# One-pass SiLU on ScalarE outside a score loop, and a last unit's maxima spread by TensorE

### What does this kernel compute?

```python
# layer 0
xn = layernorm(x)
scores = (q @ k.T + relative_position(q)) / sqrt(8)        # 16 heads of 8
local = softmax(scores) @ v
sigma = elu(q) + 1
out = (gate * local + (1 - gate) * (sigma @ M) / (sigma @ z)) @ Wo.T + bo
f = sum_e w_e * ((silu(xn @ ew1[e]) * (xn @ ew2[e])) @ ew3[e]) + shared   # 8 experts, top 2
x = x + out * silu(f)
# layer 1
xn = layernorm(x)
s = attention(xn)          # causal, amplitude and phase, softplus, tanh, cos, sin
for e in range(8):         # top 2
    h = silu(xs @ w1[e].T + b1[e])
    y += (h @ w2[e].T + b2[e]) * (xs @ w3[e].T + b3[e]) * mask[e]
z = (silu(xn @ sw1.T) * (xn @ sw2.T)) @ sw3.T
x = x + s * silu(y + z)
```

### Which lines change?

Outside layer 0's score loop ScalarE takes SiLU as one activation function (`ACT.Silu`): in all steps of the first batch's FFN, in the tail steps of the others, on the sum of the FFN, in the second half of layer 1's shared FFN, and in layer 1's experts, where VectorE's product goes and the result has two buffers. Inside the loop the tanh form stays. The loop keeps FFN steps 0 to 7; steps 8 and 9 go to the tail. The experts start at every fourth slot. Exp of the sigma term moves behind head 0 of layer 1, and its sum on GpSimd to the end of layer 1. In the last unit of layer 0 VectorE writes the maxima times a 32 by 32 identity, TensorE multiplies that by ones, which puts every maximum on all partitions in PSUM, and VectorE subtracts them from all four tiles; the drain's slots for it and for the mix are set anew.

```diff
+def silu_at_once(c, s):
+    return c == 0 or s >= TAIL_STEPS
...
-AT_MIX = 39
+AT_SPREAD, AT_LAST = 33, 36
+AT_MIX = 42
-FFN_AT = {**LOOP_AT, 35: 8, 37: 9}
+FFN_AT = LOOP_AT
-EXPERT_AT = {e: (a, a + 1, a + 2, a + 6, a + 6) for e, a in enumerate((0, 6, 11, 17, 22, 28, 33, 39))}
+EXPERT_AT = {e: (a, a + 1, a + 4, a + 4) for e, a in enumerate(range(0, 32, 4))}
...
-        HE = HH[:, 0, 1, :]
+        HE = (HH[:, 0, 1, :], AA[:, :])
...
+            def spread_last_max(b):
+                pe.wait_ge(m2_ready, due(m2_ready, b))
+                pe.wait_ge(sc_copied, due(sc_copied, b))
+                for a in range(2):
+                    last = mm(bank(B_S + 1 + a), ONE[:, :], MB[0:H * G2, 1, a * S:(a + 1) * S], start=True, stop=True)
+                last.then_inc(mt_ps, 1)
...
+            def ffn_act(c, s):
                 act.wait_ge(hu_ps, due(hu_ps, c, s + 1))
+                if silu_at_once(c, s):
+                    if c and s == TAIL_STEPS:
+                        act.wait_ge(hh_ready, due(hh_ready, c, s))
+                    elif s >= 2:
+                        act.wait_ge(hh_ready, due(hh_ready, c, s - 1))
+                    A((TH0, AA0)[s % 2], bank(ffn_banks(c, s)[0]), ACT.Silu).then_inc(th_ready, 1)
+                else:
+                    act.wait_ge(hh_ready, due(hh_ready, c, s) if s else due(hh_ready, c - 1))
+                    A(TH0, bank(ffn_banks(c, s)[0]), ACT.Tanh, scale=0.5).then_inc(th_ready, 1)
...
                 def expert_act(e):
-                    act.wait_ge(hu1_ps, due(hu1_ps, b, 3 + e))
+                    act.wait_ge(eh_ps, due(eh_ps, b, e + 1))
                     if e == 0:
                         act.wait_ge(h1_r, due(h1_r, b))
-                    else:
-                        act.wait_ge(sig1_r, due(sig1_r, b, e))
-                    A(TH[:, :], bank(B_H), ACT.Tanh, scale=0.5, bias=hb1[:, e:e + 1]).then_inc(th1_r, 1)
-                    act.wait_ge(th1_r, due(th1_r, b, 3 + e))
-                    if e:
-                        act.wait_ge(he_r, due(he_r, b, e))
-                    A(AA[:, :], TH[:, :], ACT.Identity, scale=0.5, bias=halfc).then_inc(sig1_r, 1)
+                        act.wait_ge(fo1_ps, due(fo1_ps, b, 1))
+                    elif e >= 2:
+                        act.wait_ge(fo1_ps, due(fo1_ps, b, e))
+                    A(HE[e % 2], bank(B_H), ACT.Silu, bias=w("b1", e, 1)).then_inc(he_r, 1)
+                    act.wait_ge(hu1_ps, due(hu1_ps, b, 3 + e))
                     if e >= 2:
                         act.wait_ge(y_c, due(y_c, b, e - 1))
-                    elif e == 0:
-                        act.wait_ge(fo1_ps, due(fo1_ps, b, 1))
                     A(C3[e % 2], bank(B_U), ACT.Identity, bias=w("b3", e, 1)).then_inc(c3_r, 1)
...
             def ffn_hh(c, s):
                 e, fi = s // 2, s % 2
                 dve.wait_ge(th_ready, due(th_ready, c, s + 1))
-                link(V.scalar_tensor_tensor(out=AA0, in0=TH0, scalar=1.0, in1=bank(ffn_banks(c, s)[0]), op0=ALU.add, op1=ALU.mult))
+                if silu_at_once(c, s):
+                    act_of_h = (TH0, AA0)[s % 2]
+                else:
+                    act_of_h = AA0
+                    link(V.scalar_tensor_tensor(out=AA0, in0=TH0, scalar=1.0, in1=bank(ffn_banks(c, s)[0]), op0=ALU.add, op1=ALU.mult))
...
+                            if v == NU - 1:
+                                dve.wait_ge(m2_ready, due(m2_ready, b, NU))
+                                dve.wait_ge(sub_pool, due(sub_pool, b, (T - 1) * (NU - 2)))
+                                dve.wait_ge(sub_dve, due(sub_dve, b, NU - 2))
+                                V.tensor_tensor(MB[0:H * G2, 1, :].rearrange("c (k i) -> c k i", i=NQ),
+                                                M2[:, None, :].to_broadcast([H * G2, H * G2, NQ]),
+                                                w("ident")[0:H * G2, 0:H * G2, None].to_broadcast([H * G2, H * G2, NQ]),
+                                                ALU.mult).then_inc(m2_ready, 1)
+                        if v == NU - 1:
+                            if i == AT_LAST:
+                                dve.wait_ge(mt_ps, due(mt_ps, b))
+                                for kb in range(T):
+                                    tile = region((T * v + kb) % RING * TILE, TILE)
+                                    V.tensor_tensor(tile, tile, PS[:, B_S + 1:B_S + 3, :].rearrange("p a n -> p (a n)"),
+                                                    ALU.subtract).then_inc(sub_dve, 1)
...
-                tanh1(1)
                 for n, t in enumerate(ORDER1):
                     act.wait_ge(cs_r, due(cs_r, b, n + 1))
                     A(PARTS1[:, t, 0, :, :], CS4[:, t, :, :], ACT.Copy).then_inc(hi1_r, 1)
                 for n, t in enumerate(ORDER1):
                     act.wait_ge(rest1_r, due(rest1_r, b, n + 1))
                     A(PARTS1[:, t, 1, :, :], R4[:, t, :, :], ACT.Copy).then_inc(mid1_r, 1)
+                shared1(1)
...
-                def expert_h(e):
-                    dve.wait_ge(sig1_r, due(sig1_r, b, e + 1))
-                    dve.wait_ge(fo1_ps, due(fo1_ps, b, e + 1))
-                    V.scalar_tensor_tensor(out=HE, in0=bank(B_H), scalar=w("b1", e, 1), in1=AA[:, :],
-                                           op0=ALU.add, op1=ALU.mult).then_inc(he_r, 1)
```

More of the change, by code:

```diff
@@ L177, in program @@
         NM = sb("NM", [H * T // 2, P])
-        NR = sb("NR", [H * T // 2, P])
+        NR = R1[0:H * T // 2, :, :].rearrange("p t c -> p (t c)")
         NMP = sb("NMP", [H * T // 2, 2, 3, P], BF16)
@@ L184, in program @@
         GBV = sb("GBV", [P, D])
+        ONE = sb("ONE", [H * G2, P])
         IDB = sb("IDB", [P, P], BF16)
@@ L193, in program @@
         cols = sb("cols", [P, 8])
-        gate_e, gate_s, gate, omg, epsc, qbias, halfc = (cols[:, i:i + 1] for i in range(7))
+        gate_e, gate_s, gate, omg, epsc, qbias = (cols[:, i:i + 1] for i in range(6))
         LG, EQ, KEY, OH1, OH2, WM = (sb(f"rt{i}", [P, T, E]) for i in range(6))
@@ L286, in program @@
         fo_ps, fo_used = (sem(n, E + 1) for n in ("ffn_psum", "ffn_added"))
-        ga_tanh, ga_ready = (sem(n) for n in ("silu_tanh0", "silu0"))
+        ga_ready = sem("silu0")
         sc_ps, sc_copied = (sem(n, G2 * SLOTS0) for n in ("scores_psum", "scores_copied"))
         red_done, p_ready, pv_done = (sem(n, SLOTS0) for n in ("maxed", "probs", "pv"))
[L291 to L295, removed]
+        m1_ready, ctx_ready = (sem(n, NU) for n in ("max_of_keys", "ctx"))
+        mt_ps, m2_ready = (sem(n, NU + 1) for n in ("max_transposed_or_spread", "max_rows_or_diagonal"))
+        sub_pool, sub_dve = sem("shifted_pool", (T - 1) * (NU - 1)), sem("shifted_dve", NU - 1 + T)
+        dm_out = sem("max_in_dram", 16 * (NU - 1))
+        mb_in0, mb_in1 = sem("max_spread_even", 8 * NU), sem("max_spread_odd", 8 * (NU - 2))
         mb_in = (mb_in0, mb_in1)
@@ L314, in program @@
         wb_in = (wb_in0, wb_in1, wb_in2, wb_in3)
-        xs_r, y_c, y_add, he_r, c3_r, c3m_r, sig1_r = (
-            sem(n, E) for n in ("xs", "expert_term", "y_added", "hidden1", "gate1_rows", "gate1_masked", "sigmoid1"))
-        hu1_ps, th1_r = (sem(n, E + 2) for n in ("hu1_psum", "tanh1"))
+        xs_r, y_c, y_add, eh_ps, he_r, c3_r, c3m_r = (
+            sem(n, E) for n in ("xs", "expert_term", "y_added", "expert_psum", "hidden1", "gate1_rows", "gate1_masked"))
+        hu1_ps, th1_r = sem("hu1_psum", E + 2), sem("act1", 2)
         h1_r, fo1_ps = sem("hh1", 2), sem("ffn1_psum", E + 1)
@@ L406, in _ @@
                     sp.wait_ge(c3m_r, due(c3m_r, b - 1))
-                for u in range(NU):
+                for u in range(NU - 1):
                     sp.wait_ge(m2_ready, due(m2_ready, b, u + 1))
@@ L497, in split_keys, with sigma @@
                     nc.gpsimd.tensor_scalar(QMAX, F3[:, 0, :], 0.0, None, ALU.max).then_inc(qmax_ready, 1)
-                    pool.wait_ge(qexp_ready, due(qexp_ready, c))
-                    pool.wait_ge(qmax_ready, due(qmax_ready, c))
-                    nc.gpsimd.tensor_tensor(SG, QMAX, QMIN, ALU.add).then_inc(sg_ready, 1)
+            def sigma(c):
+                pool.wait_ge(qexp_ready, due(qexp_ready, c))
+                pool.wait_ge(qmax_ready, due(qmax_ready, c))
+                nc.gpsimd.tensor_tensor(SG, QMAX, QMIN, ALU.add).then_inc(sg_ready, 1)
             def rstd_next(c):
@@ L516, in _ @@
                 split_keys(0, piece)
+            sigma(0)
             rstd_next(1)
@@ L575, in _ @@
                 if not last:
-                    pool.wait_ge(y_add, due(y_add, b))
+                    sigma(b + 1)
+                    pool.wait_ge(sg_ready, due(sg_ready, b + 1))
                     for g in range(2):
@@ L979, in _ @@
                             attn_out(b, c)
-                    if i == AT_MIX + 2:
+                    if i == AT_SPREAD:
+                        spread_last_max(b)
+                    if i == AT_MIX + 3:
```

(84 more changed lines are left out.)

24 lines of the change are left out of this document (11 added, 13 removed).

### What does the profiler show before the change?

How to read it: one execution, slowest core, us unless ns; L and a number is a source line. 1 busy time by engine, 2 the same in 40 slices (tenths; PEclk the granted TensorE clock), 3 DMA queues, 4 the chain that set the end, 5 groups by cost and what they waited for, 6 DMA issues and landing times.

```text
span 1175.8 us, 27731 instructions
## 1 busy us (share of the span) xinstructions
PE 870.2 (74%) x11832; PEld 553.7 (47%) x11832; DVE 745.4 (63%) x1373; ACT 582.1 (50%) x942; POOL 427.4 (36%) x259
## 2 busy tenths in 40 slices
PE   4988986587687898559677889657768777544776
PEld 2566773244346675325334677424433667322333
DVE  6767776667546776567753777656752578673641
ACT  3216773643354776443254577364335478371254
POOL 5103663044320747022522365304341077502420
PEclk8988997789898999779899899778989889576899
DMA  7901110097023111059104111009702221009000
GB/s 275 253 1 38 54 42 20 1 293 235 3 57 78 52 57 38 1 183 314 34 2 109 48 49 56 20 0 274 246 2 56 65 83 58 20 26 312 22 2 10
DMA packets 52411, 102.60 MB, mean 87 GB/s; under 512 B 6216, under 2 KB 40152, under 8 KB 48424
## 3 DMA queue, kind: packets, MB, share of 16 engines
q1 hardware_dynamic: 52288, 100.83, 28.5%
HBM read 70.95 MB, written 29.87 MB: 86 GB/s over the span
## 4 chain that ended last, share of the span: by engine, by line
PE 44%; DVE 24%; ACT 14%; issue 7%; DMA 6%; POOL 4%; SPq 1%; DVEq 0%; ACTq 0%; POOLq 0%
PE PS L645 5%; PE PS L665 5%; DVE R L1511 4%; PE PS L650 4%; POOL RG L532 4%; PE PS L732 3%; PE PS L827 3%; PE PS L812 3%; PE PS L894 3%; ACT RG L1252 3%; PE PS L817 2%; PE PS L725 2%; DMA QR<-d_e 2%; DVE FB L1351 2%; PE PS L878 2%
## 5 line engine op out<-in xcount | busy, mean ns | idle before, releaser
L532 POOL TENSOR_TENSOR RG<-RG,MB 128x1024 f32<-128x1024 f32 x96 | 227.0, 2394 | 159.5 <-DMA MB<-d_m 159.5
L1511 DVE TRANSPOSE_TENSOR_REDUCE R<-RG 128x32 f32<-128x1024 f32 x128 | 158.0, 1239 | 85.2 <-ACT RG L1149 83.2
L1149 ACT ACTIVATE RG<-PS 128x512 f32<-128x512 f32 x256 | 146.1, 600 | 103.3 <-PE PS L732 79.0
L1663 DVE TENSOR_REDUCE M<-PS 128x1 f32<-128x512 f32 (+3 forms) x176 | 107.0, 638 | 72.9 <-PE PS L847 71.7
L1107 ACT ACTIVATE RG<-RG 128x1024 f32<-128x1024 f32 x128 | 134.2, 1060 | 19.8 <-POOL RG L532 19.4
L1252 ACT ACTIVATE RG<-PS 128x384 f32<-128x384 f32 (+1 forms) x192 | 89.4, 543 | 46.7 <-PE PS L880 46.2
L767 PE MATMUL PS<-RG,VP 128*32 128x64 f32 x4096 | 89.2, 231 | 30.4 <-ACT RG L1107 28.3
L725 PE MATMUL PS<-QBD,KS 128*128 128x64 bf16 x2048 | 101.6, 199 | 13.4 <-DMA QR<-d_e 12.1
L732 PE MATMUL PS<-QR,ET 128*128 128x32 bf16 x2560 | 105.2, 194 | 0.0
L725 PEld LDWEIGHTS PS<-QBD,KS 128*128 128x128 bf16 x2048 | 87.4, 102 | 37.0 <-issue 28.7
L845 PE MATMUL PS<-KS,QR 128*128 128x128 bf16 (+3 forms) x256 | 65.6, 312 | 46.5 <-DVE M L1663 33.9
(11 more groups left out here) (246 smaller groups left out, 1600.8 us busy)
## 6 DMA issues: line engine op xcount, KB each, us to landing
MB<-d_m SPq DMA_DIRECT2D x32, 512.0 KB, 3.7
MB<-d_w SPq DMA_DIRECT2D x16, 512.0 KB, 4.4
RG<-d_w SPq DMA_DIRECT2D x16, 512.0 KB, 12.4
d_c<-RG SPq DMA_DIRECT2D x28, 256.0 KB, 4.5
KS<-d_k SPq DMA_DIRECT2D x16, 384.0 KB, 5.6
QR<-d_e SPq DMA_DIRECT2D x8, 768.0 KB, 8.3
KS<-d_c SPq DMA_DIRECT2D x8, 768.0 KB, 8.8
QR<-d_c SPq DMA_DIRECT2D x8, 768.0 KB, 9.5
```

The lines of the kernel that those rows point to most:

```text
L532: nc.gpsimd.tensor_tensor(tile, tile, MB[:, u % 2, :], ALU.subtract).then_inc(sub_pool, 1)
L1149: A(tile[:, :, g * NQ:(g + 1) * NQ], bank(B_S + n % NSB).rearrange("p (h q) -> p h q", h=H), ACT.Copy).then_inc(sc_copied, 1)
L1511: V.tensor_reduce(R1[:, kb, :], tile.rearrange("p (a c) -> p a c", c=32), AX.X, ALU.max, apply_transpose=True).then_inc(red_done, 1)
L1663: V.tensor_reduce(M1[:, :].rearrange("p (h t) -> p h t", t=T)[:, h0:h0 + heads, tile], bank(bank1(i), heads * width).rearrange("p (a k) -> ...
```

### How fast was the old version?

| | |
|---|---|
| median of 3 runs | 1168.62 us (1167.42 to 1178.18) |
| profiled execution, its own time | 1177.62 us |
| its span in the profile | 1175.8 us |
| PE busy | 870.2 us (74%) |
| VectorE busy | 745.4 us (63%) |
| ScalarE busy | 582.1 us (50%) |
| GpSimd busy | 427.4 us (36%) |
| granted TensorE clock, mean share of full speed | 0.884 |
| chain that ended last | PE 44%, DVE 24%, ACT 14%, issue 7%, DMA 6%, POOL 4% |

### What happened to the run time?

Change in run time: -3.5%.

| | before | after |
|---|---|---|
| median | 1173.40 us (4 runs, 1167.42 to 1178.22) | 1132.53 us (4 runs, 1131.02 to 1137.61) |
| ratio of the runs | | 0.9649, 95% interval 0.9600 to 0.9697 |
| span of the profiled execution | 1175.8 us | 1128.3 us |

The change makes the kernel 3.5% faster. From here on the median of before has one run more than in the table ahead of the prediction.

A forecast was written before the change was run, and what follows sets the result against it. The prediction took one long serial chain through four equal batches as the bound, with no engine full. It summed 1168.6 - 24 - 14 + 3 + 5 = 1139 us and said 1137 us, range 1114 to 1160.

The forecast's parts named there:

- The experts' chain: Layer 1's score stage: one activation replaces three steps, 1.5 us less per expert, 49 us at most, half counted: 24 us gain.
- The experts' slots: Layer 1's experts, packed into four slots each: no gain counted; in the slower case GpSimd and TensorE hold the old pace.
- The last unit's maxima spread by TensorE: End of layer 0: diagonal, spread and VectorE subtractions replace store, DMA and GpSimd subtractions, 3.5 us per batch, 14 us gain.
- Two FFN steps moved: From layer 0's score loop to the full stage behind it: up to 8.3 us cost, net plus 1 us three times, 3 us.
- Table loads: Silu brings two more per batch on ScalarE at 1.28 us, half of them exposed: 5 us cost.

### Why was the prediction right, and which terms were not?

The kernel went from 1173.40 to 1132.53 us, a ratio of 0.9649 (0.9600 to 0.9697). The main cause is layer 1's experts: one activation with two result buffers in the place of tanh, half-and-shift and product, in slots that end ahead of the second score pass. The four score stages of layer 1 fell from 378.8 to 335.3 us, 43.5 of the span's 47.5 us: about 30 us by the activation with its two buffers and 13 to 15 us by the slots. The prediction said 1137 us, from 1114 to 1160 us, and so held the time. That the sum came so close is in part luck: it gave 14 us to the last unit's spread, which was not worth that, and nothing to the experts' slots, which were worth about as much.

- **The experts' chain, predicted 24 us: right in its mechanism, a little low.** It said that 1.5 us goes from each expert's serial steps and that half is kept. With the three steps and the one buffer put back the kernel took 1161.76 us (ratio 0.9884) and those stages 366.1 us instead of 335.3: 30.8 us, or 0.96 us for each of the 32 experts where the prediction kept 0.75. Among the first experts of a batch the spacing fell from 5.50 to 3.67 us, 1.83 us and not 1.5: ScalarE now works on one expert while TensorE is at the next, and over the first five experts of batch 1 TensorE went from one matmul to the next. Over the last experts of the batch the spacing is wider again (7.44 us between the last two), so not all of it is kept. Whether the two buffers or the dropped steps bring it was not tested apart.
- **The experts' slots: missed as a gain.** The prediction put the experts' new slots, one every four slots, at nothing, and named them only as a risk, with other engines at the old pace. The new slots alone, in the kernel before, gave 1157.30 us (ratio 0.9836), 14.9 us less in those stages. With Silu and the old slots the kernel took 1148.24 us (ratio 0.9766), and those stages 13.7 us more than in the new slots: two experts of each batch then stand among the heads' exp, with 16 table loads more.
- **The last unit's maxima spread by TensorE, predicted 14 us: nothing that can be told.** This is the step that failed. The prediction put 9.5 us, the sum of the diagonal, the spread and four subtractions on VectorE, in the place of a store, a DMA and GpSimd's subtractions, 12.7 us or more. With the spread and without it, the mix at its old slot in both, the kernel took 1126.33 and 1126.27 us. The sum of the instructions was nearly right, by errors that cancel: in batch 1 the diagonal took 3.17 us and not 1.2, the spread 1.98 us and not 1.7, the four subtractions 4.60 us and not 6.6, 9.75 us in all. What it left out is the wait: the subtractions began 2.9 us after the spread was ready, behind other VectorE work in the program's order. From maxima to last subtraction it was 12.8 us in that batch, against 13.1 us before. The time of a DMA and of GpSimd was exchanged for as much of VectorE's.
- **Two FFN steps moved, predicted plus 3 us: about right.** The tails went from 110.5 to 121.8 us and the loops from 471.4 to 462.5 us, 2.4 us in sum. With the old drain as a whole (those steps, the last unit and the mix) put back, the kernel took 1131.16 us, ratio 0.9608 (0.9544 to 0.9673), with tails of 103.6 us: between the profiles of that kernel and of after the two steps cost 18.2 us in the tails, 12.4 us came back in the loops, and 6.8 us in the layer-1 score stages, where the code is the same and the cause is not shown. The tails with eight steps, now by Silu, are 6.9 us shorter than before. The drain part of the change is worth nothing that these runs can tell.
- **Table loads, predicted plus 5 us: more of them stand on the chain, their cost is not separated.** There are 10 more (23 instead of 13), 12.8 us of ScalarE, eight of them in the batches. Half of those were counted as exposed; in the trace six of the eight, 7.7 us, stand on the chain that ended last, both in each of the first three batches and none in the last. The stages that hold them got shorter all the same. The preparation of layer 1, which holds one of the two, went from 130.4 to 127.1 us, where two VectorE steps of the shared FFN are gone; with the same code it took 125.7 to 130.6 us in other profiles, so the 3.3 us say little.

The Trainium skill's page "ScalarE: Activation LUTs" (What ACT_TABLE_LOAD costs) gives 1283 ns for a load and 1380 ns of draining besides, 2.66 us in all. The load agrees with the 1283 ns of this trace. The draining is not to be seen here: in the chain of after

```profile
495.94 1.28 ACT L1217
497.23 0.01 issue
497.24 0.61 ACT TH L1217
```

the load begins 0.02 us after the copy ahead of it ended (at 495.92) and the activation begins 0.01 us behind the load. So the measured 1.28 us holds for a switch in this kernel.

What the runs leave open: the rest of the change, which is Silu in the tails, the start-up and the shared FFN, and the new drain. All of it together with the new slots, but without Silu in the experts, took 1161.76 us, and the new slots alone took 1157.30 us; their intervals (0.9817 to 0.9952 and 0.9776 to 0.9897) overlap. The score loops of layer 0 took 464.2 and 471.4 us in the profiles of two kernels with the same instructions there, at granted clocks of 0.93 and 0.89 in the first loop; the 8.9 us that the loops lost are therefore not shown to be the change's. Why the kernels with the tanh form in the new slots were granted more (0.889 to 0.902 in their eight executions, against 0.880 to 0.889 before and 0.880 to 0.888 after) stays open too.

### What carries over to other kernels?

Shorten the serial steps between two matmuls of the engine that everything passes through, and give the result two buffers, so that the next expert's matmuls fill the wait: both together brought 1.83 us per expert where nothing else set the pace, and 0.96 us on average over the stage. End side work before the stage that ScalarE's exp fills: the slots alone were worth 14.9 us here. Put calls that need another table together, away from exp: with two experts of each batch among the exp calls there were 16 loads more, 20.5 us of ScalarE. When work moves from DMA and GpSimd to VectorE, read its place in VectorE's program: a result that was ready 2.9 us before its reader's turn gained nothing here.

### What did the runs show of the hardware?

The diagonal has 1024 columns on 32 partitions and took VectorE 3.17 us in batch 1, although a subtraction of 1024 columns on 128 partitions from PSUM took 1.21 us each time. It began at 441.18, while GpSimd's three subtractions ran until 443.27, and ended at 444.35, 1.08 us after them. (Times of this section are of the kernel after.) In the last batch VectorE's lines read:

```profile
966.48 2.10 DVE L1570 TENSOR_TENSOR MB<-M,WA 32x1024 f32<-32x1024 f32 x1
968.50 3.36 DVE L1584 TENSOR_TENSOR RG<-RG,MB 128x1024 f32<-128x1024 f32 x1
...
972.06 2.03 DVE L1596 TENSOR_SCALAR RDN<-RDN,cols 128x16 f32<-128x16 f32 x1
974.13 0.29 DVE L1600 TENSOR_TENSOR CN<-PS,RDN 128x128 f32<-128x128 f32 x1
```

beside this one of GpSimd:

```profile
965.15 8.91 POOL L541 TENSOR_TENSOR RG<-RG,MB 128x1024 f32<-128x1024 f32 x3 [3.34 <-DMA MB<-d_m]
```

A product over 16 columns takes 2.03 us instead of its usual 0.23 us and ends at 974.09, within 0.03 us of GpSimd's end at 974.06; GpSimd's three take 8.91 instead of 7.04 us. These lines read as if either engine held the other up for a whole instruction. The 16 subtractions with an input in PSUM took 1210 to 1217 ns each; those with both inputs in SBUF, of the same size, 1180 to 3357 ns. The Trainium skill's page "SBUF — State Buffer" (SBUF: two separate sides) says that VectorE and GpSimd share a pair of ports which whoever comes first holds for a whole instruction, for VectorE's operations with two SBUF inputs or in a two-port mode. The trace agrees with it for the operations with two SBUF inputs; in which mode the product over 16 columns ran, it doesn't show. A wait until 443.27, 2.1 us after its start, would account for the 2.0 us by which the diagonal of batch 1 went over its estimate of 1.2 us.
